# Softmax denominators of a mixture-of-experts combination: from an extra product column to sums on another engine

### Which function is being tuned?

```python
x = _layernorm(x)                                   # [b, 256, 128]
logits = jnp.einsum('bnd,esd->bnes', x, se)         # 16 experts x 64 slots = 1024 slots
dispatch = softmax(logits, axis=1)                  # over the tokens
combine = softmax(logits.reshape(b, n, -1), axis=-1)  # over the 1024 slots
slots = jnp.einsum('bnd,bnes->besd', x, dispatch)
gate = gelu(einsum('besd,edf->besf', slots, Wg) + bg)
up = einsum('besd,edf->besf', slots, Wu) + bu
eout = einsum('besf,efo->beso', gate * up, Wd) + bd   # [b, 1024, 128]
return einsum('bns,bso->bno', combine, eout)
# and outside: x = x + 0.5 * mixture(_layernorm(x))
```

### What does the change do?

Three additions on POOL fold `comb` from 8 slot tiles to 4, 2 and 1, written over `disp_t`. Within `down(5)`, TensorE multiplies that sum by a two-column tile of 2.0, once for each half of the tokens, into free columns of the bank of tile 5; VectorE takes both reciprocals at once ahead of `experts_out(5)`. The combination has 128 columns and `eout` no spare ones.

```diff
@@ POOL
+            def combine_sums(st):
+                pool.wait_ge(*reached(f"{st}_comb", BANKS_L))
+                n, src = ST // 2, comb
+                for step in range(3):
+                    pool.tensor_tensor(comb_sum[:, 0:n], src[:, 0:n], src[:, n:2 * n], ALU.add).then_inc(sem(f"{st}_comb_sum"), 1)
+                    if step < 2:
+                        pool.wait_ge(*reached(f"{st}_comb_sum", step + 1))
+                    n, src = n // 2, comb_sum
...
             affine_rows("m0")
             pool.wait_ge(sem("ld_late"), 16)
             pool.dma_start(ffw_hi[:], ins["ffw"][:, 0:H2]).then_inc(sem("ffw_hi"), 16)
+            combine_sums("m0")
             reciprocal_deviation("la")
...
             affine_rows("m1")
+            combine_sums("m1")
@@ TensorE
+                def token_totals(bank):
+                    pe.wait_ge(*reached(f"{st}_comb_sum", 3))
+                    if st == "m0":
+                        pe.wait_ge(sem("twos"), 1)
+                    for i in range(PER):
+                        pe.matmul(ps[:, bank, TOTAL_AT + 2 * i:TOTAL_AT + 2 * i + 2], comb_sum[:, 0, half(i)], twos[:], start=True, stop=True,
+                                  skip_group_check=True)
...
                 def down(t):
                     pe.wait_ge(*reached(f"{st}_hmid_t", t + 1))
...
+                    if t == TOTAL_TILE:
+                        token_totals(2 + t % 2)
                     for f in range(2):
...
-                        mm = pe.matmul(ps[:, 6 + i, 0:D + 1], comb[:, t, half(i)], eout[:, t, 0:D + 1], start=t == 0, stop=t == ST - 1)
+                        mm = pe.matmul(ps[:, 6 + i, 0:D], comb[:, t, half(i)], eout[:, t, :], start=t == 0, stop=t == ST - 1)
@@ VectorE
-                    dve.memset(eout[:, :, D:D + 2], 2.0).then_inc(sem("twos"), 1)
+                    dve.memset(twos[:], 2.0).then_inc(sem("twos"), 1)
...
                 def experts_out(t):
                     dve.wait_ge(*reached(f"{st}_down", t + 1))
+                    if t == TOTAL_TILE:
+                        dve.reciprocal(zcol[:], ps[:, 2 + t % 2, TOTAL_AT:TOTAL_AT + 2 * PER:2]).then_inc(sem(f"{st}_zcol"), 1)
...
+                dve.wait_ge(*reached(f"{st}_zcol", 1))
                 for i in range(PER):
                     dve.wait_ge(*reached(f"{st}_combined", i + 1))
-                    dve.reciprocal(zcol[:, i:i + 1], ps[:, 6 + i, D:D + 1]).then_inc(sem(f"{st}_zcol"), 1)
-                for i in range(PER):
-                    dve.wait_ge(*reached(f"{st}_zcol", i + 1))
                     dve.scalar_tensor_tensor(x[:, i, :], ps[:, 6 + i, 0:D], zcol[:, i:i + 1], x[:, i, :], ALU.mult, ALU.add).then_inc(sem(f"{st}_x"), 1)
```

More of the change, by code:

```diff
@@ L58 @@
 LEAD = 4
+TOTAL_TILE, TOTAL_AT = 5, 256
 WARM = {"start": 16, "m0": 10, "la_features": 2, "la_kv": 2, "la_sums": 3, "la": 0, "m1": 10, "f0": 4, "fa_sums": 3, "fa": 8}
@@ L69 @@
     disp_a=BANKS_L // 2, disp_b=BANKS_L // 2, slots=BANKS_L, slots_t=BANKS_L, max_part=PER, max_turned=1, negmax_n=1, shifted=BANKS_L,
-    comb=BANKS_L, gate_up=ST, biased=ST, gelu=ST, hmid=ST, hturned=ST, hmid_t=ST, down=ST, eout=ST, combined=PER, zcol=PER)
+    comb=BANKS_L, gate_up=ST, biased=ST, gelu=ST, hmid=ST, hturned=ST, hmid_t=ST, down=ST, eout=ST, combined=PER, comb_sum=3, zcol=1)
 FFN_TOTALS = dict(
@@ L139, in build @@
         zeros = sb("zeros", [P, 512], BF16)
+        twos = sb("twos", [P, 2])
         z = {st: sb(f"z_{st}", [P, PER, D]) for st in STAGES}
@@ L179, in build @@
         hmid_t = sb("hmid_t", [P, 2, FE], F32, moe)
-        eout = sb("eout", [P, ST, D + 2], F32, moe)
+        eout = sb("eout", [P, ST, D], F32, moe)
         zcol = sb("zcol", [P, PER], F32, moe)
@@ L241, in build @@
         SH = ST // 2
+        comb_sum = disp_t[:, 0:ST // 2]
         @block.sync
@@ L449, in combine @@
                         pe.wait_ge(*reached(f"{st}_slots_t", BANKS_L))
-                        if st == "m0":
-                            pe.wait_ge(sem("twos"), 1)
                     for i in range(PER):
-                        mm = pe.matmul(ps[:, 6 + i, 0:D + 1], comb[:, t, half(i)], eout[:, t, 0:D + 1], start=t == 0, stop=t == ST - 1)
+                        mm = pe.matmul(ps[:, 6 + i, 0:D], comb[:, t, half(i)], eout[:, t, :], start=t == 0, stop=t == ST - 1)
                         if t == ST - 1:
@@ L944, in experts_out @@
                     dve.wait_ge(*reached(f"{st}_down", t + 1))
-                    dve.tensor_tensor(eout[:, t, 0:D], ps[:, 2 + t % 2, 0:D], bd_bc[:, t, :], ALU.add).then_inc(sem(f"{st}_eout"), 1)
+                    if t == TOTAL_TILE:
+                        dve.reciprocal(zcol[:], ps[:, 2 + t % 2, TOTAL_AT:TOTAL_AT + 2 * PER:2]).then_inc(sem(f"{st}_zcol"), 1)
+                    dve.tensor_tensor(eout[:, t, :], ps[:, 2 + t % 2, 0:D], bd_bc[:, t, :], ALU.add).then_inc(sem(f"{st}_eout"), 1)
                 if st == "m1":
```

### What does the profiler show before the change?

One profiled execution on the slowest core, in us unless ns is written; L12 is line 12 of the kernel. 1 busy time (PEld: TensorE's weight loads), 2 busy tenths in 40 slices (PEclk: granted clock), 3 DMA queues, 4 the chain that ended last, 5 costly groups with the idle time before them and its releaser, 6 DMA issues.

```text
span 157.9 us, 2301 instructions; the slowest of 8 cores (147.6 to 157.9 us)
## 1 busy us (share of the span) xinstructions
PE 139.8 (89%) x819; PEld 92.5 (59%) x819; DVE 85.1 (54%) x248; ACT 69.5 (44%) x170; POOL 15.4 (10%) x27
## 2 busy tenths in 40 slices
PE   6829996388799988869999999998999899989994
PEld 2217784012357745538862457756999457638993
DVE  0685680333265274568778578374541577576321
ACT  3033878211133503148575313505777254617860
POOL 0351000000001040370000000020000400020000
PEclk9975999855599999999888888888888888888888
DMA  4999999999999993000000000000000000000001
GB/s 120 198 201 168 209 190 224 401 289 309 347 378 308 353 339 156 0 0 0 0 4 0 0 0 0 6 0 4 4 0 0 0 0 6 0 4 4 0 0 33
DMA packets 6493, 16.80 MB, mean 106 GB/s; under 512 B 336, under 2 KB 3024, under 8 KB 6096
## 3 DMA queue, kind: packets, MB, share of 16 engines
q1 hardware_dynamic: 5776, 13.60, 31.8%
q0 software_dynamic: 144, 2.62, 4.9%
q10 hardware_dynamic: 560, 0.40, 1.0%
HBM read 16.49 MB, written 0.13 MB: 105 GB/s over the span
## 4 chain that ended last, share of the span: by engine, by line
PE 57%; DMA 13%; SPq 12%; DVE 7%; ACT 4%; POOL 2%; issue 2%; POOLq 0%; DVEq 0%
DMA wx<-in_wx 13%; PE ps L530 11%; PE ps L418 8%; PE ps L453 6%; PE ps L441 6%; PE ps L316 6%; SPq L249 6%; SPq L255 5%; PE ps L575 3%; PE ps L383 3%; PE ps L561 2%; ACT disp_t L654 2%; PE ps L522 1%; POOL rstd_f L269 1%; PE ps L525 1%
## 5 line engine op out<-in xcount | busy, mean ns | idle before, releaser
L418 PE MATMUL ps<-wx,slots_t 128*64 128x512 f32 x64 | 22.3, 792 | 6.0 <-DMA wx<-in_wx 6.0
L934 DVE SCALAR_TENSOR_TENSOR gate_up<-ps,rz_s,bgu_bc 128x512 f32<-128x512 f32 x16 | 12.0, 747 | 13.3 <-PE ps L418 9.4
L322 PE MATMUL ps<-zeros 128*128 128x512 bf16 x58 | 17.7, 456 | 1.2 <-DVE zeros L886 1.2
L725 ACT COPY hmid_t<-ps 128x256 f32<-128x256 f32 x16 | 6.0, 372 | 27.9 <-PE ps L316 27.9
L530 PE MATMUL ps<-act_hi,ffw_hi 128*128 128x256 f32 x64 | 13.2, 313 | 0.4 <-ACT act_hi L760 0.4
L418 PEld LDWEIGHTS ps<-wx,slots_t 128*64 128x64 f32 x64 | 4.1, 160 | 14.3 <-issue 14.0
L945 DVE TENSOR_TENSOR eout<-ps,bd_bc 128x128 f32<-128x128 f32 x16 | 4.7, 291 | 14.5 <-PE ps L441 14.4
L530 PE MATMUL ps<-act_lo,ffw_hi 128*128 128x256 f32 x64 | 12.4, 303 | 0.0
L453 PE MATMUL ps<-eout,comb 128*128 128x129 f32 x64 | 11.9, 315 | 0.0
L441 PEld LDWEIGHTS ps<-wx,hmid_t 128*64 128x64 f32 x128 | 8.2, 151 | 6.3 <-issue 4.3
L530 PEld LDWEIGHTS ps<-act_hi,ffw_hi 128*128 128x128 f32 x64 | 10.9, 219 | 1.0 <-ACT act_hi L760 0.8
(11 more groups left out here) (170 smaller groups left out, 234.0 us busy)
## 6 DMA issues: line engine op xcount, KB each, us to landing
wx<-in_wx SPq DMA_DIRECT2D x8, 768.0 KB, 19.1
ffw<-in_ffw SPq DMA_DIRECT2D x1, 2816.0 KB, 33.2
ffw_hi<-in_ffw POOLq DMA_DIRECT2D x1, 2560.0 KB, 15.6
bgu_bc<-in_bgu SPq DMA_DIRECT2D x2, 1024.0 KB, 17.3
late<-in_late SPq DMA_DIRECT2D x1, 1186.0 KB, 19.5
disp<-in_slot_embeds SPq DMA_DIRECT2D x2, 256.0 KB, 5.7
bd_bc<-in_bd SPq DMA_DIRECT2D x2, 256.0 KB, 18.8
early<-in_early ACTq DMA_DIRECT2D x1, 194.5 KB, 6.0
```

The source lines that it names most:

```text
L322: pe.matmul(ps[:, bank, :], zeros[:, 0:P], zeros[:], start=True, stop=True, skip_group_check=True)
L418: mm = pe.matmul(ps[e * SLOTS:e * SLOTS + SLOTS, 4 + t % 2, :], slots_t[:, t * P + e * SLOTS:t * P + e * SLOTS + SLOTS], wx[:, 2 * t + e, ...
L934: dve.scalar_tensor_tensor(gate_up[:, t % LEAD, :], ps[:, 4 + t % 2, :], rz_s[:, t:t + 1], bgu_bc[:, t, :], ALU.mult, ALU.add)\
```

### How long did it take before?

| what | value |
|---|---|
| time, median of 3 (lowest to highest) | 150.0 us (149.23 to 150.51) |
| profiled execution, span of its slowest core, core 4 | 157.9 us, mean granted clock 0.836 |
| profiled execution, span of core 0 / core 7 | 149.7 us, clock 0.932 / 147.6 us, clock 0.942 |
| busy share in core 4: PE, PEld, DVE, ACT, POOL | 89%, 59%, 54%, 44%, 10% |
| chain that ended last: PE, DMA, SPq, DVE, ACT, POOL | 57%, 13%, 12%, 7%, 4%, 2% |
| combination products (line 453), 64 records, 129 columns | 11.9 us busy |
| HBM read | 16.49 MB |

### What did the forecast say?

TensorE was taken to bound the kernel where the change acts. First mixture +1.6 +0.3 -0.5, second +0.3 -0.35, together +1.4 us, +1.6 with POOL and VectorE slowing each other: 151.6 us, between 150.2 and 153.3.

### What happened to the run time?

The edit cost 4.4% of the run time.

The kernel takes 156.35 us (median of 5, 155.68 to 156.81) against 150.0 us: 1.0439 times the time before, 95% interval 1.039 to 1.0488, and above the forecast's range, which ended at 153.3 us. On another chip the ratio was 1.0456 (1.0265 to 1.0647). On the chips of the experiments pairs of cores often ran at a lower clock after the first mixture, in the kernel before too and in every run with the additions moved ahead of the wait, so there the mean span of the other cores (mean granted clock above 0.9) is given beside the whole time.

What follows compares the result with a forecast made beforehand.

Steps and rivals of the forecast that it cites:

- That the additions queue behind the late weights and hold TensorE: First mixture: POOL's sums, queued behind the feed-forward cast, end near 53.2 us; tile 5's product began at 51.65 us.
- TensorE stalls about 1.6 us: First mixture, tile 5: TensorE waits about 1.6 us for POOL's sums.
- With nothing to make it up: First mixture: TensorE runs without a gap to the combination's end, so its stall of about 1.6 us is paid in full.
- In the second mixture they are free: Second mixture: POOL's additions cost nothing; combination weights are complete at 82.7 us, tile 5's product starts only at 98.98 us.
- A little for POOL and VectorE slowing each other: Whole kernel: mutual slowing of POOL and VectorE raises the added time from +1.4 to +1.6 us.
- The savings at the ends: Each mixture's end: reciprocals leave the chain, first x row-block waits less; 0.5 us saved in the first, 0.35 in the second.
- The small products: TensorE, each mixture: four weight loads and tiny matmuls add about 0.3 us each time.

### Why was the prediction wrong?

The main cause is the place of POOL's three additions in its instruction list. In the first mixture they stood behind the wait for the late weights and the issue of the cast of the feed-forward weights. So the sums were done 5.4 us after the late weights landed (slowest core). TensorE, which uses them in tile 5, stalled for them, and in six of the eight cores it then worked at half its clock. With only those additions moved ahead of that wait, the cores whose clock was not lowered after the first mixture took 148.1 us, against 147.9 us for the kernel before and 154.4 us for the change on the same chip.

- **That the additions queue behind the late weights and hold TensorE: right.** The forecast put the end of the sums 5.3 us after the arrival of the late weights; they ended after 5.4 us, and the small products that use them began at 52.30 us, 5.7 us after the arrival (46.62 us, slowest core).
- **"TensorE stalls about 1.6 us": under half of what came.** This was read from one core of the trace before, where tile 5's product (`down`) began 3.8 us after the late weights landed. In six of the eight cores of that trace it began 1.1 to 2.4 us after. With the change, `down` of tile 5 was due at 48.8 us in the slowest core and the small products began at 52.30, 3.5 us late. The difference of two arrivals should have been read in every core.
- **"With nothing to make it up", so a stall priced at its own length: the missed term.** A stall of TensorE also took its clock. In the slowest core the granted clock fell from 2.4 to 1.2 GHz, and the rest of the mixture took 8.55 us, against 6.13 us in a core of the same run that kept its clock: 2.4 us more. Six of eight cores lost the clock, at a cost of 1.5 to 2.4 us. From the late weights to its end the first mixture took 13.2 to 14.2 us where the clock fell, 11.8 us where it did not, and 8.1 us on average before the change. With products of zeros put into the stall, seven cores of eight kept the clock, and four of them took 11.6 us; in the other three the added products themselves outlasted the stall.
- **"In the second mixture they are free": wrong by 0.5 us.** The sums were early, but beside POOL's first addition VectorE's first product of gate and up took 0.96 us, not 0.43, and TensorE waited for it. The additions alone, with nobody reading their sums, lengthened the second mixture from 34.1 to 34.6 us. The Trainium skill, "SBUF — State Buffer", section "Who interferes with whom", says that a VectorE instruction with two SBUF inputs contends with a GpSimd one that reads SBUF, and that the ports they share are an exclusive lock; the trace agrees (in the first mixture 0.42 us became 3.23 us beside an addition of 2.36 us, and `eout`, with one input in PSUM, kept its 0.28 us).
- **"A little for POOL and VectorE slowing each other", 0.2 us: too small, but not the main cause.** The additions alone, put into the kernel before, cost the first mixture 0.9 us on average, of the 5.1 us that the change cost there.
- **The savings at the ends: half the forecast.** From the start of the last tile's combination to the first deviation of the next layer norm, the first mixture went from 2.04 to 1.80 us and the second from 2.06 to 1.90 us: 0.24 and 0.16 us, not 0.5 and 0.35. The small products cost 0.35 us, as estimated (0.3).

Put together for the slowest core, first mixture: 3.5 (stall) + 2.4 (clock) + 0.35 (products) - 0.24 (end) = 6.0 us; the mean of the cores by the trace is 5.1 us. Second mixture: 0.53 (VectorE) + 0.34 (products) - 0.16 (end) = 0.7 us. Linear attention between them took 0.4 us less. So the traces account for 5.4 of the measured 6.35 us; the rest is not traced. The late weights' arrival, from which the first mixture is counted here, spread over 1.9 us between the cores of the profiled run.

### What carries over to other kernels?

When work moves to an idle engine, read that engine's list for what it waits for just ahead of the new work: it may be a transfer that the result has nothing to do with. Take the difference of two arrivals from all cores, not from the one on the page, and price a stall of TensorE with the clock that it may lose. Idle time of POOL was not free for VectorE here, where both read SBUF tiles; look for products of two SBUF operands that TensorE waits for.

### What did the runs show of the hardware?

- In the slowest core of the change the clock fell to 0.50 about 0.3 us into the second of two idle stretches of TensorE, of 1.46 and 1.75 us with 0.44 us of work between them. In core 0 one stretch of 3.47 us had the same end, but there the work resumed at 1.00 and the clock fell about 1.4 us later. Stretches of 1.98 and 0.31 us with 1.9 us between them (core 7) left it at 1.00, and so did single ones of 1.56 and 2.01 us with the additions alone. The Trainium skill, "TensorE: Matmul & The Clock Gate", section "HAM oscillation — how this bites in real kernels", describes a wait for data that brings the clock down, so that the work behind it starts slowly; the trace agrees in the slowest core (0.50 when the small products began), and in core 0 the slow work came a little after the start.
- A held instruction counts as busy: VectorE's 3.23 us is no idle time in the profile, and shows only as a mean that grew.
- VectorE's held product started 0.58 us ahead of POOL's addition by the profile (46.82 against 47.40, while POOL issued the cast) and still ended 0.3 us after it. Whether the issue of the cast took part in holding it wasn't tried.
